# Returned rows two beats earlier, half of U's moves on VectorE, and marks laid out in twos

### What is the reference?

```python
xn  = layernorm(x)                        # x: 4 x 1024 x 128, fp32
# attention: a gated delta rule, 16 heads of 8, one step per token
#   S = lam*S;  S += beta * k (x) (v - k^T S);  o = q^T S     (q = k = rmsnorm(xn))
att = layernorm(xn @ W.T + o)
# experts: the top 2 of 8 by softmax, beside one shared expert
ffn = sum_e mlp_e(xn) * combine[:, e] + mlp_shared(xn)        # mlp: relu(x @ fc.T)^2 @ proj.T
out = x + att + ffn
```

### What does the change do?

It has three parts. The marks of a set lie as four groups of two side by side, where all eight lay side by side; `find` reads every second bf16 of a group in place of every eighth. In beats with a half of a tile, no piece of the solve and no finish (67 to 76), VectorE makes the moves of u of two of the four batches. The eight finishes stand in beats 77 to 84, where they stood in 79 to 86.

```diff
+OHS = 2
...
-FINISH = {j: n for n, j in enumerate(range(SLOTS_END + 4, len(PLAN))) if n < NF}
+FINISH = {j: n for n, j in enumerate(range(SLOTS_END + 2, len(PLAN))) if n < NF}
...
+def shares(j):
+
+    _, h, lo, _, hi = PLAN[j]
+    return h is not None and lo == hi and j not in FINISH
...
+        def by_two(ap):
+            return ap.rearrange("p (g x c) -> p g x c", g=OHC // OHS, c=OHS)
+
+        lanes, slots = marks(P, OHS), marks(SLOTS, OHS)
...
+        row_mark = [by_two(marks(P * OHC)) for n in range(2)]
+        slot_mark = [by_two(marks(SLOTS * OHC)) for n in range(2)]
+
+        tagged = [by_two(marks(2 * SLOTS * OHC)) for n in range(2)]
...
+        def wait_ux(eng, h):
+
+            eng.wait_ge(ux_made, h + 1)
+            if shared_u[h]:
+                eng.wait_ge(ux_dve, shared_u[h])
...
-                for b in range(B):
+                for b in range(batches):
...
-                    u_out(h)
+                    u_out(h, B // 2 if shares(j) else B)
...
-                    return ap[:, pairs].unsqueeze(1).to_broadcast([P, count, OHC])
+                    two = ap[:, pairs].rearrange("p (g c) -> p g c", c=OHS)
+                    return two.unsqueeze(2).to_broadcast([P, OHC // OHS, count, OHS])
...
+            def u_half(h):
+
+                dve.wait_ge(u_ps, h + 1)
+                if h >= 2:
+                    dve.wait_ge(r_ps, h - 1)
+                for b in range(B // 2, B):
+                    rows = slice(b * TS, (b + 1) * TS)
+                    ins = v.tensor_copy(UX[h % 2][rows, b, :], psU[h // 2 % 2][rows, :])
+                ins.then_inc(ux_dve, 1)
...
                 solve(lo, mid)
+                if shares(j):
+                    u_half(h)
                 norm_before(at)
...
-                    ins = mm(psname, row_mark[n % 2][:, :, j], tagged[n % 2][:, :, j],
+                    ins = mm(psname, row_mark[n % 2][:, j // OHS, :, j % OHS], tagged[n % 2][:, j // OHS, :, j % OHS],
...
-                pe.wait_ge(ux_made, h + 1)
+                wait_ux(pe, h)
```

More of the change, by code:

```diff
@@ L314, in marks @@
             return ap.rearrange("p (a b) -> p a b", b=shape[1]) if len(shape) == 2 else ap
-        lanes, slots = marks(P, OHC), marks(SLOTS, OHC)
+        def by_two(ap):
+            return ap.rearrange("p (g x c) -> p g x c", g=OHC // OHS, c=OHS)
+        lanes, slots = marks(P, OHS), marks(SLOTS, OHS)
         tag = marks(TOPK * NT)
         row_b, tile_b = marks(TOPK * NT), marks(TOPK * NT)
-        row_mark = [marks(P, OHC) for n in range(2)]
-        slot_mark = [marks(SLOTS, OHC) for n in range(2)]
-        tagged = [marks(2 * SLOTS, OHC) for n in range(2)]
+        row_mark = [by_two(marks(P * OHC)) for n in range(2)]
+        slot_mark = [by_two(marks(SLOTS * OHC)) for n in range(2)]
+        tagged = [by_two(marks(2 * SLOTS * OHC)) for n in range(2)]
         at_x = [0]
@@ L418, in build @@
         y_out = [sem(f"y_out{i}") for i in range(NY)]
+        ux_dve = sem("ux_dve")
         u_ps, ux_made, r_ps, r_made, t_read = sem("u_ps"), sem("ux_made"), sem("r_ps"), sem("r_made"), sem("t_read")
@@ L463, in unit_down @@
                 eng.wait_ge(y_ps, t + 1)
+        shared_u = []
+        for j_, (_, h_, _, _, _) in enumerate(PLAN):
+            if h_ is not None:
+                shared_u.append((shared_u[-1] if shared_u else 0) + shares(j_))
+        def wait_ux(eng, h):
+            eng.wait_ge(ux_made, h + 1)
+            if shared_u[h]:
+                eng.wait_ge(ux_dve, shared_u[h])
         block = ctx.enter_context(nc.Block())
@@ L541, in _ @@
                     (slot_no, [[1, SLOTS]], 0, 0),
-                    (lanes, [[1, P], [0, OHC]], 0, 0),
-                    (slots, [[1, SLOTS], [0, OHC]], 0, 0),
+                    (lanes, [[1, P], [0, OHS]], 0, 0),
+                    (slots, [[1, SLOTS], [0, OHS]], 0, 0),
                     (tag, [[1, TOPK * NT]], 1, 0),
@@ L771, in decayed, with u_out @@
                 a.activation(psR, psR, ACT.Copy, scale=powr[:, TB:TB + 1]).then_inc(r_decayed, 1)
-            def u_out(h):
+            def u_out(h, batches):
                 if h == 0:
@@ L1012, in per_pair, with over_pairs @@
                 def per_pair(ap, count):
-                    return ap[:, pairs].unsqueeze(1).to_broadcast([P, count, OHC])
+                    two = ap[:, pairs].rearrange("p (g c) -> p g c", c=OHS)
+                    return two.unsqueeze(2).to_broadcast([P, OHC // OHS, count, OHS])
+                def over_pairs(ap, count):
+                    return ap.unsqueeze(1).to_broadcast([P, OHC // OHS, count, OHS])
                 if n >= 2:
                     dve.wait_ge(mark_ps, n - 1)
-                v.tensor_tensor(slot_mark[u], slots, per_pair(tile_b, SLOTS), ALU.is_equal).then_inc(slot_marked, 1)
-                v.tensor_tensor(row_mark[u], lanes, per_pair(row_b, P), ALU.is_equal).then_inc(marked, 1)
+                v.tensor_tensor(slot_mark[u], over_pairs(slots, SLOTS), per_pair(tile_b, SLOTS), ALU.is_equal).then_inc(slot_marked, 1)
+                v.tensor_tensor(row_mark[u], over_pairs(lanes, P), per_pair(row_b, P), ALU.is_equal).then_inc(marked, 1)
                 dve.wait_ge(slot_marked, n + 1)
-                v.tensor_tensor(tagged[u][:, 0:SLOTS, :], slot_mark[u], per_pair(tag, SLOTS), ALU.mult).then_inc(marked, 1)
-                v.tensor_scalar(tagged[u][:, SLOTS:2 * SLOTS, :], slot_mark[u], lane[:, :], None, ALU.mult).then_inc(marked, 1)
+                v.tensor_tensor(tagged[u][:, :, 0:SLOTS, :], slot_mark[u], per_pair(tag, SLOTS), ALU.mult).then_inc(marked, 1)
+                v.tensor_scalar(tagged[u][:, :, SLOTS:2 * SLOTS, :], slot_mark[u], lane[:, :], None, ALU.mult).then_inc(marked, 1)
             shared_in_xs(1)
@@ L1173, in mask_state @@
                                 ALU.mult).then_inc(r_made, 1)
+            def u_half(h):
[6 more added lines that the diff above has]
+                ins.then_inc(ux_dve, 1)
             def norm_a(i):
                 u, q = i // 4 % 2, i % 4
-                dve.wait_ge(ux_made, 2 * i + 2)
+                wait_ux(dve, 2 * i + 1)
                 if q == 0 and i >= 8:
```

### What did one profiled run look like?

One profiled execution on the slowest core, in us unless ns is written; L12 is line 12 of the kernel. 1 busy time (PEld: TensorE's weight loads), 2 busy tenths in 40 slices (PEclk: granted clock), 3 DMA queues, 4 the chain that ended last, 5 costly groups with the idle time before them and its releaser, 6 DMA issues.

```text
span 441.4 us, 10040 instructions
## 1 busy us (share of the span) xinstructions
PE 375.3 (85%) x3172; PEld 280.8 (64%) x3172; DVE 353.9 (80%) x731; ACT 316.9 (72%) x842; POOL 181.6 (41%) x200
## 2 busy tenths in 40 slices
PE   0479989998999889998989999988998898798970
PEld 0347878776988567666566666665675675566670
DVE  5949984878898997899798889989978973323896
ACT  1767967253676587888778878866978777989870
POOL 5083200042448856444645554544647554220000
PEclk9999999998999999999999999999999999999995
DMA  8520011051234433332323333332323324207715
GB/s 219 166 62 2 0 40 35 1 210 48 70 100 132 119 90 97 103 108 79 110 75 99 109 86 95 108 105 78 95 87 108 95 93 112 58 25 217 184 44 131
DMA packets 37826, 41.89 MB, mean 95 GB/s; under 512 B 5168, under 2 KB 26032, under 8 KB 37648
## 3 DMA queue, kind: packets, MB, share of 16 engines
q1 hardware_dynamic: 28752, 29.83, 22.9%
q0 software_dynamic: 4544, 9.32, 7.3%
q10 hardware_dynamic: 4480, 2.10, 1.9%
HBM read 32.38 MB, written 8.85 MB: 93 GB/s over the span
## 4 chain that ended last, share of the span: by engine, by line
PE 46%; DVE 30%; ACT 14%; issue 8%; DMA 1%; ACTq 0%; DVEq 0%
PE ps L1332 11%; PE ps L1430 7%; DVE tmp L1129 6%; PE ps L1368 5%; DVE tmp L1148 5%; ACT xn L782 5%; DVE xs L1228 4%; PE ps L1355 4%; PE ps L1418 4%; PE ps L1473 3%; ACT sh L684 3%; DVE xn L1047 2%; PE ps L1487 2%; DVE R L1170 2%; PE ps L1394 2%
## 5 line engine op out<-in xcount | busy, mean ns | idle before, releaser
L606 POOL DMA_INDIRECT slot_y<-slot_sb,dest_of x71 | 77.8, 1095 | 120.3 <-ACT slot_sb L843 114.8
L600 POOL DMA_INDIRECT slot_sb<-table,row_of x71 | 80.2, 1129 | 70.1 <-DVE row_of L1102 46.4
L684 ACT ACTIVATE sh<-ps 128x512 f32<-128x512 f32 x103 | 61.5, 597 | 37.5 <-PE ps L1332 35.9
L1332 PE MATMUL ps<-slot_sb,wst 128*128 128x128 f32 x568 | 79.6, 283 | 7.7 <-ACT sh L684 4.0
L1332 PEld LDWEIGHTS ps<-slot_sb,wst 128*128 128x128 f32 x568 | 69.7, 192 | 18.3 <-issue 16.7
L1129 DVE TENSOR_TENSOR tmp<-ps,GY 128x1024 f32<-128x1024 f32 (+3 forms) x88 | 74.7, 876 | 8.2 <-PE ps L1430 7.3
L782 ACT COPY xn<-ps 32x128 f32<-32x128 f32 x256 | 65.5, 256 | 20.1 <-PE ps L1473 17.8
L1170 DVE TENSOR_TENSOR R<-ps,same 128x512 f32<-128x512 f32 x64 | 43.9, 686 | 41.8 <-PE ps L1487 41.4
L1368 PE MATMUL ps<-pj_sb,sh 128*128 x568 | 75.6, 276 | 0.0
L1368 PEld LDWEIGHTS ps<-pj_sb,sh 128*128 128x128 f32 x568 | 71.8, 197 | 0.6 <-issue 0.6
L1148 DVE SCALAR_TENSOR_TENSOR tmp<-tmp,powr 128x1792 f32<-128x1792 f32 (+13 forms) x56 | 67.9, 1212 | 0.3
(11 more groups left out here) (170 smaller groups left out, 464.4 us busy)
## 6 DMA issues: line engine op xcount, KB each, us to landing
wst<-fcT SPq DMA_DIRECT2D x71, 256.0 KB, 2.8
table<-xn SPq DMA_DIRECT2D x4, 512.0 KB, 3.2
pj_sb<-pjT SPq DMA_DIRECT2D x1, 2048.0 KB, 8.1
KT<-slot_y SPq DMA_DIRECT2D x8, 256.0 KB, 4.9
tmp<-slot_y SPq DMA_DIRECT2D x8, 256.0 KB, 5.3
slot_sb<-table,row_of POOLq DMA_INDIRECT x71, 3.1
slot_y<-slot_sb,dest_of POOLq DMA_INDIRECT x71, 2.3
xs<-x SPq DMA_DIRECT2D x8, 128.0 KB, 4.4
```

The costliest lines, as they stand in the source:

```text
L600: g.indirect_dma_start(out=xg[t % XG], out_offset=None, in_=table, in_offset=bass.IndirectOffsetOnAxis(ap=row_of[:, t:t + 1], axis=0)).the ...
L606: g.indirect_dma_start(out=slot_y, out_offset=bass.IndirectOffsetOnAxis(ap=dest_of[:, t:t + 1], axis=0), in_=ys[t % NY], in_offset=None).t ...
L684: a.activation(hr[n % 2], psH[n % 2], ACT.Relu).then_inc(h_relu, 1)
L1332: ins = mm(psH[n % 2][:, f * P:f * P + P], w[:, f * P:f * P + P], of, start=True, stop=True)
```

### What were the times without the change?

| | before |
|---|---|
| median time | 446.41 us |
| profiled execution: its time | 443.11 us |
| its span | 441.4 us |
| busy: TensorE matmul, VectorE, ScalarE | 375.3, 353.9, 316.9 us |
| TensorE busy, 60 to 97 us | 37.00 of 37.00 us |
| VectorE busy, 60 to 97 us | 26.52 us |
| ScalarE, VectorE busy, 350 to 412 us | 52.90, 28.91 of 62.00 us |
| VectorE, TensorE busy, 412 to 441.4 us | 25.13, 15.16 of 29.40 us |
| granted TensorE clock, 60 to 97, 350 to 412, 412 to 441.4 us | 1.00, 1.00, 0.82 |

### Faster or slower?

The edit saved 3.9% of the run time.

The kernel takes 428.68 us (median of 4 runs, 427.89 to 429.42) where the kernel before took 446.2 us in the same comparison: a ratio of 0.9614, 95% interval 0.9578 to 0.965, or 17.5 us less. The forecast was 432.5 us, range 427 to 438.5. Over all its runs the kernel before spread from 442.56 to 446.78 us, with medians of 444.85 and 445.11 us in two later comparisons; its profiled execution, at 443.11 us, was one of its quick ones. So the two traces are only 13.7 us apart (span 441.4 and 427.7 us). In the table, a find is the eight products over one set of marks, the names are the numbers of the tokens that stand in the slots, and R is the masked copy of the delta rule's state.

A forecast was written before the change was run, and what follows sets the result against it. It took TensorE to pace the marks' stage, ScalarE to be nearly full in the ten beats and VectorE to set the tail: 8.5 + 4 + 3 = 15.5 us, 431 us, less 1.5 us for waits: 432.5 us, range 427 to 438.5.

The forecast's parts named there:

- the marks: Matching tokens to slots: TensorE sets the pace; eight finds give back 8.8 us, about 8.5 us arrive, later stages shift whole.
- the moves of u: Ten beats after the solve: ScalarE nearly full; two of its four moves leave 0.53 of 1.05 us, about 4 us saved.
- the finishes: VectorE's tail: two finishes fewer save 4.66 us of additions, lengthen earlier beats by some 1.5 us, 3 us net.
- new waits: Allowance of 1.5 us taken off the summed gain of 15.5 us, tied to no stage.
- Sizing a find at 0.95 us: Marks' stage: with marks 4 bytes apart like fp32 numbers, a find takes about 0.95 us instead of 2.05.
- just fits: Marks' stage: VectorE's eight sets at about 1.7 us and some 10 us beside fit between the finds.
- This rival: Marks' stage: VectorE's comparisons at half pace, 1.3 us more a set, 10.6 us in all; near 448 us; slower, chance 0.03.
- The wait of 1 to 2 us: Returned rows: loads start at 398.74, so finish 0, two beats earlier, may wait 1 to 2 us, into VectorE's idle time.

The follow-up runs named there:

- the copy of the kernel before: The kernel before, unchanged, run and profiled once more against the kernel before: 444.30 us, ratio 0.9988, interval 0.9965 to 1.0011.

### Why the prediction held in its sum and missed in three terms

The main cause of the shorter time is the layout of the marks. With the new layout alone the kernel took 433.62 us where the kernel before beside it took 444.85: 11.2 us less (6.5 to 12.1 us by the interval of their ratio, wide through one run of 438.66 us). With everything but the layout it took 439.87 us, again 11.2 us above the whole change at 428.68, which was timed in another comparison. TensorE's products over the marks went from 256 to 67.5 ns each, and the stage from the first find (eight products over one set of marks) to the reading of its result from 31.78 to 22.28 us (in the trace of the layout alone, without a fall of the clock). Everything behind starts on that result: with the layout alone R, the copy of the delta rule's state, came 10.6 us earlier in the first beat that has it and 10.7 us earlier in beat 65, of which 0.5 us lay ahead of the first find. At the end of that trace 9.7 us were left, after a fall of the clock behind beat 65.

The forecast was a sum of 8.5 us for the marks, 4 for the moves of u and 3 for the finishes, less 1.5 for new waits. It put the time at 432.5 us; 428.68 lies within its range, and it had the three causes and their places. Term by term:

- **The marks, 8.5 us forecast.** The mechanism, reads that lie too far apart, was right. Sizing a find at 0.95 us, after the fp32 products of 114 ns, was the first miss: it took 0.54 us. Eight finds gave up 8 x (2.05 - 0.54) = 12.1 us of TensorE's work. That VectorE's own work "just fits" between the finds was the second miss: its product of the keys, 4.42 us, sits before the seventh set of marks, and TensorE waits 2.14 us for that set. Whether the product would cost less behind the last set was not tried. The two misses partly cancel: 9.5 us arrive in the stage by the traces, 11.2 us by the medians. The Trainium skill says in "SBUF — State Buffer", section "Door 1: The DMA port swizzle", that two hits in a line of 16 bytes give full speed. With marks 8 bytes apart, two to such a line, a product took 129 ns, about twice the 67.5 ns at 4 bytes; here the measurement decides, and it is the distance that counts.
- **A slower kernel, if runs of two marks halved VectorE's pace.** This rival did not come about. VectorE's comparison of 1024 marks takes 0.68 us before and after, though its inner runs fell from eight numbers to two. The Trainium skill, "VectorE: DVE Perf Modes", section "What auto-detection actually checks", lets a two-source operation take two results a cycle when every tensor is 16-bit with a step of one; the equal times agree with it.
- **The moves of u, 4 us forecast.** VectorE takes two of the four moves of u from PSUM in ten beats. 3.5 us by the traces from beat 65 to beat 76 (38.99 to 35.50 us), 2.6 us by the medians of the kernels with and without them (431.06 and 433.62 us, both with the new layout and the late finishes). Right in kind, a little too large: VectorE's two moves take 0.60 us against the 0.52 of ScalarE's two, and each beat keeps its chain from u over the update to R.
- **The finishes, 3 us forecast.** VectorE adds the returned rows two beats earlier. This was the third miss. The tail on VectorE did get shorter: from R in beat 76 to the end of VectorE's work it is 34.44 us where it was 37.99, 3.55 us less. But 2.05 us of that went to a wait the forecast had not counted: ScalarE issues sixteen stores of the output one behind the other, only after all its other work, from 418.14 us on, and is still at it 3.3 us after VectorE is done. Net 1.5 us by the traces of before and after, 2.4 us by the medians with the finishes early and late (428.68 and 431.06 us, not timed side by side). With twelve of those stores given to SyncE the end stood 2.9 us behind VectorE's last instruction instead of 5.0. The wait of 1 to 2 us that the forecast feared for the first finish does not appear.

That the sum came out near the traces' 14.5 us (9.5, 3.5 and 1.5) is partly luck. The 1.5 us taken off for new waits had no place in it, and the traces show two waits of 2.14 and 2.05 us that the forecast did not have; the finds, each 0.41 us shorter than forecast, 3.3 us in all, made up for what these waits cost beyond the 1.5 us.

The measured 17.5 us is more than those 14.5 us. It is taken against four runs of the kernel before with a median of 446.2 us; thirteen later runs of it had 444.85 us, which leaves 16.2 us. The first trace of that kernel took 443.11 us at a mean granted clock of 0.985, and 26 of thirty later runs had 0.977 or less and took 443.85 us or more. One fall of the clock in the second trace of it made the marks' stage 1.4 us longer. Whether the change makes such falls rarer was not tested, and the rest was not separated.

### What carries over to other kernels?

Look at the distance between neighbouring numbers that TensorE reads, not only at their number or type: here a product of bf16 numbers 16 bytes apart took 256 ns, and of those 4 bytes apart 67.5 ns, while VectorE wrote the layout in twos in the same time. When one engine's work is cut, follow the next-slowest engine's program through the same stage, step by step: its total may fit, and one long instruction in the wrong place (4.42 us here) still makes the other wait (2.14 us). When the last engine of a tail gets faster, count the issue of the stores behind it: sixteen in a row from ScalarE took 7.8 us.

### What did the runs show of the hardware?

The time of a product of 128x128 by 128x142 bf16 marks went almost in proportion to the distance of the numbers read: 67.5 ns at 4 bytes, 129 ns at 8, 256 ns at 16. The type was the same in all three, and VectorE took the same time to write each layout. Their weight loads took 99, 118 and 144 ns, a weaker dependence. Both operands of a product changed their distance together, so which of the two sets the pace was not tried, nor was a distance of 2 bytes.

TensorE's granted clock fell to its lower level, 1.2 GHz, for about 3 us in some executions, which made the marks' stage 1.35 to 1.6 us longer. In the trace of the whole change it fell at 79.0 us, after TensorE had stood 2.14 us and then run 1.4 us at full clock; in the trace with the layout alone the same wait of 2.14 us was followed by no fall. In the copy of the kernel before and in the kernel with everything but the layout it fell behind the first find, after a wait of 1.41 us, and in the first trace of the kernel before the same wait was followed by none.

ScalarE issued the sixteen stores of the output at the end of the whole change in 7.8 us, 428 ns each by the median.
